# Attention of a fused attention and mixture-of-experts kernel: projections stored compactly and spread through DRAM, score products in four row groups

## The chip, the cores and the metric

The kernel runs on one core of a Trainium2 chip. The metric is the device time of one launch in microseconds (us). A core has TensorE (matrix products, into the PSUM memory), VectorE (DVE in the profile), ScalarE (ACT), GpSimd (POOL), SyncE (SP, whose queue starts most DMA transfers) and 16 DMA engines that move data between DRAM and the on-chip SBUF.

## The reference, cut to what matters

Two layers, each followed by a residual sum and a layer norm. The first is a differential attention over 32 samples of 256 tokens, with 128 channels and 16 heads. The second is a mixture of 8 experts beside a shared one; the change leaves its computation alone.

```
q1, q2, k1, k2 = x @ q1_w, x @ q2_w, x @ k1_w, x @ k2_w   # 16 heads of 8
v = x @ v_w                                               # 16 heads of 16
att1 = softmax(causal(q1 @ k1.T / sqrt(8)))
att2 = softmax(causal(q2 @ k2.T / sqrt(8)))
y = (att1 - lam * att2) @ v          # lam: one number for each head
y = (y - mean(y)) / sqrt(var(y) + 1e-5) * (1 - LAMBDA_INIT)   # over the 16 of a head
x = layernorm(x + y @ c_w)
x = layernorm(x + experts(x) + shared(x))
```

## The kernel before, in words

All operands of the products are 32-bit. A number is split into a part that TensorE's fast 32-bit format holds and a rest (`_hi` and `_lo`), and a product is the sum of three, as `product3` does (lines 594 to 599).

Attention works through its samples in halves of 8 heads (`o` counts them; `g` is the half within a sample; a half has two quads `q` of 4 heads). `m` is 0 or 1 for the two softmaxes, `u` the head within a quad. In a half:

- `project` (L601) makes four tiles of 128 rows by 512 (k and q of both quads). The weights are laid out so that each head has 32 rows, and the 8 channels stand in them three times. ScalarE rounds (`round_proj`, L345) and VectorE combines (`stack`, L450) so that the 32 rows hold the high and low parts in the order in which one product of 24 rows gives the full score.
- `spread` (L217, on SP's queue) copies each tile's four groups of 32 rows to the diagonals of a zeroed tile, `k_diag` or `q_diag`: 4 DMAs for a tile pair. With the block diagonal as one operand, a product of 128 rows gives the scores of one head.
- `max_scores` (L618): scores with queries on the rows, a causal mask added by a product, into one of three PSUM banks; VectorE takes the maximum of each row (`maximum`, L494). There are 12 such items in a half, `j` = 0 to 11.
- `shift` and `add_shift` (L659, L460): the maxima are transposed and added to `q_stack` as a 25th row, and `q_diag` is spread from it.
- `exp_scores` (L642): the scores again, with keys on the rows and the maximum subtracted by that row; ScalarE's exponential writes `probs` (512 wide, L372), GpSimd zeroes what the causal mask excludes (`mask`, L280).
- `attend` (L670): probabilities times values, a column of ones giving the denominators; ScalarE saves, TensorE transposes, VectorE scales each of the two softmaxes (`scale_y`, L465).

The order is written out by hand in one function `iteration` for each engine: the items of the maxima of one half stand beside the last 8 exponential items of the half before. Between them, in `iteration` of TensorE, stand the projections of the next half and `attend`. The tail of a sample (mean, variance and power of -0.5 on GpSimd, output projection, layer norm, store to `x1`) runs one sample behind. The feed-forward part begins when all of `x1` is stored (L994 is its first DMA).

Of the kernel before, what the change touches and what calls it, by code (L numbers as in the profile page):

```python
# [7 lines left out]
B, T, C = 32, 256, 128  # L8
# [5 lines left out]
OCT = QUADS // 2  # L14
UNITS = 4
ITEMS = 3 * UNITS
EARLY = 4
# [27 lines left out]
def build(nc, x, q1_w, q2_w, k1_w, k2_w, v_w, c_w, lambda_q1, lambda_k1, lambda_q2, lambda_k2,  # L45
          gate_w, gate_b, w1, b1, w2, b2, ws1, bs1, ws2, bs2, out):
    ctx = ExitStack()
    with ctx:
        def sb(name, shape, dt=F32):
            return ctx.enter_context(nc.sbuf_tensor(name, shape, dt))  # L50

        def sem(name):
            return ctx.enter_context(nc.semaphore(name))

        x1_dram = nc.dram_tensor("x1_dram", [P, B * NQT, C], F32, kind="Internal").ap()
        t = dict(x=x, q1_w=q1_w, q2_w=q2_w, k1_w=k1_w, k2_w=k2_w, v_w=v_w, c_w=c_w,
                 lambdas=(lambda_q1, lambda_k1, lambda_q2, lambda_k2), x1=x1_dram, out=out)
        banks = [ctx.enter_context(nc.psum_tensor(f"bank{i}", [P, 512], F32)) for i in range(8)]
        ident = sb("ident", [P, P])
        with ExitStack() as own:  # L60
            attention(nc, lambda n, s, d=F32: own.enter_context(nc.sbuf_tensor(n, s, d)), sem, banks, ident, t)
# [5 lines left out]
def attention(nc, sb, sem, banks, ident, t):  # L67


    ident_bf = sb("ident_bf", [P, P], BF16)  # L70
    causal = sb("causal", [P, P], BF16)
    w_raw = sb("w_raw", [P, 4, C])
    w_stack = sb("w_stack", [P, 4, QUADS, 4, 32])
    w_hi = sb("w_hi", [P, 4, QUADS, 4, 32], F32R)
    w_lo = sb("w_lo", [P, 4, QUADS, 4, 32], F32R)
    vw = sb("vw", [P, H * DV])
# [7 lines left out]
    pat_row = sb("pat_row", [1, 5, P])  # L84
    one = sb("one", [1, 1])
    pat = sb("pat", [P, 5])
    x_in = sb("x_in", [P, NQT, C])
# [3 lines left out]
    rounded = sb("rounded", [P, 4, 2 * T], F32R)  # L91
    q_stack = [sb(f"q_stack{i}", [P, 2, 2, T], F32R) for i in range(2)]
    k_stack = [sb(f"k_stack{i}", [P, 2, 2, T], F32R) for i in range(2)]

    q_diag = [sb(f"q_diag{i}", [P, 2, UNITS, 2 * T], F32R) for i in range(2)]
    k_diag = [sb(f"k_diag{i}", [P, 2, UNITS, 2 * T], F32R) for i in range(2)]
    maxima = sb("maxima", [P, NQT, 2, 2, P])
    v_aug = sb("v_aug", [P, NQT, H, 32])
    probs = [sb(f"probs{i}", [P, ITEMS, 512]) for i in range(2)]
    y_sb = sb("y_sb", [P, 2, 2, T])  # L100
    y_rden = sb("y_rden", [P, QUADS, 2, NQT, 4])
    y_norm = sb("y_norm", [P, 2, NQT, H, DV])
    y_diff = sb("y_diff", [P, NQT * H, DV])
    y_cent = sb("y_cent", [P, NQT * H, DV])
    y_sq = sb("y_sq", [P, NQT * H, DV])
    y_sum = sb("y_sum", [P, NQT * H])
    y_mean = sb("y_mean", [P, NQT * H])
    y_var = sb("y_var", [P, NQT * H])
    y_rstd = sb("y_rstd", [P, NQT * H])
# [7 lines left out]
    neg_half = sb("neg_half", [P, NQT * H])  # L117
    x1 = sb("x1", [P, NQT, C])

    max_bank, exp_bank, t_bank = (banks[0], banks[1], banks[4]), banks[2:4], banks[7]  # L120
    proj_bank = banks[5:7]
    x_bank = proj_bank[1]
    y_bank = (t_bank, max_bank[2])
    shift_bank = exp_bank
    yt_bank = ((proj_bank[0], t_bank), (t_bank, proj_bank[0]))


# [5 lines left out]
    pat_ready = sem("pat_ready")  # L133
    consts_ready = sem("consts_ready")
    x_in_loaded = sem("x_in_loaded")
# [4 lines left out]
    proj_ready = sem("proj_ready")  # L140
    round_done = sem("round_done")
    stack_done = sem("stack_done")
    diag_zeroed = sem("diag_zeroed")
    k_diag_in = [sem(f"k_diag_in{u}") for u in range(UNITS)]
    q_diag_in = [sem(f"q_diag_in{u}") for u in range(UNITS)]
# [5 lines left out]
    shift_done = sem("shift_done")  # L151
# [6 lines left out]
    y_scaled = sem("y_scaled")  # L158
    dve_step = sem("dve_step")
    waits_passed = sem("waits_passed")  # L160
    pool_step = sem("pool_step")
    z_counted = sem("z_counted")
    sum_done = sem("sum_done")
    diff_done = sem("diff_done")
    sq_done = sem("sq_done")
    var_done = sem("var_done")
    heads_done = sem("heads_done")
# [3 lines left out]
    z_done = sem("z_done")  # L171
    mv_done = sem("mv_done")
# [5 lines left out]
    tiled = lambda a: a.rearrange("b (t p) c -> b p t c", p=P)  # L178
    x_t = tiled(t["x"])
    LAM_SUM = 19  # L180

    def wait_apart(eng, s, value):


        eng.wait_ge(s, value)
        eng.sem_inc(waits_passed, 1)


    def wait(eng, s, value):
        if not isinstance(value, int) or value > 0:  # L190
            eng.wait_ge(s, value)

    def loop(eng, iteration):

        iteration(0, True, False)
        with eng.Fori(1, B - 1) as n:
            iteration(n, True, True)
        iteration(B - 1, True, True)
        iteration(B, False, True)

    blk = nc.Block()
    with blk as block:

        @block.sync
        def _(sp):
            sp.sem_inc(x1_stored, 16)
            sp.sem_inc(z_done, 1)
            for i, name in enumerate(("q1_w", "q2_w", "k1_w", "k2_w")):
                sp.dma_start(w_raw[:, i, :], t[name]).then_inc(weights_in, 16)
            sp.dma_start(vw[:], t["v_w"]).then_inc(weights_in, 16)  # L210
# [4 lines left out]
            sp.dma_start(x_in[:], x_t[0]).then_inc(x_in_loaded, 16)  # L215
# [9 lines left out]
            def store_x1(n):  # L225

                sp.wait_ge(x1_done, n - 1)
                sp.dma_start(t["x1"][:, bass.ds(NQT * (n - 2), NQT), :], x1[:]).then_inc(x1_stored, 16)

            sp.wait_ge(diag_zeroed, 4)  # L230
            sp.wait_ge(stack_done, 2)
            spread(k_stack, k_diag, k_diag_in, 0)

            def iteration(n, start, end):
                if end and not (isinstance(n, int) and n < 2):
                    store_x1(n)
                if start and (not isinstance(n, int) or n < B - 1):

                    sp.wait_ge(xT_ready, n + 1)
                    sp.dma_start(x_in[:], x_t[n + 1]).then_inc(x_in_loaded, 16)  # L240
                if end:

                    sp.wait_ge(z_done, n)
                    sp.dma_start(x_res[:], x_t[n - 1]).then_inc(x_res_loaded, 16)
                for g in range(OCT):
                    o = OCT * n + g
                    more = start and (g == 0 or not isinstance(n, int) or n < B - 1)
                    if start:
                        sp.wait_ge(shift_done, 2 * o + 2)
                        spread(q_stack, q_diag, q_diag_in, g)  # L250
                    if more:

                        sp.wait_ge(stack_done, 4 * (o + 1) + 2)
                        spread(k_stack, k_diag, k_diag_in, 1 - g)

            iteration(0, True, False)
            iteration(1, True, True)
            with sp.Fori(2, B - 1) as n:
                iteration(n, True, True)
            iteration(B - 1, True, True)  # L260
            iteration(B, False, True)
            store_x1(B + 1)
            sp.wait_ge(x1_stored, 16 * (B + 1))

        @block.gpsimd
        def _(pool):
# [3 lines left out]
            pool.wait_ge(setup_pool, 3)  # L270
# [4 lines left out]
            for d in (*q_diag, *k_diag):  # L275
                nc.gpsimd.memset(d[:].bitcast(F32), 0.0).then_inc(diag_zeroed, 1)
            pool.wait_ge(setup_pool, 5)
            nc.gpsimd.tensor_copy(ident_bf[:], ident[:]).then_inc(consts_ready, 1)

            def mask(o, g, items):  # L280

                for j in items:
                    wait_apart(pool, exp_done, ITEMS * o + j + 1)
                    if j % 3 == 2:
                        v = probs[g][:, j, :].rearrange("p (a q) -> p a q", q=P)
                    else:
                        v = probs[g][:, j, :].rearrange("p (a q) -> p a q", q=T)[:, :, 0:P]
                    nc.gpsimd.affine_select(out=v, in_=v, compare_op=ALU.is_ge, fill=0.0, base=0,  # L288
                                            pattern=[[0, v.shape[1]], [1, P]],
                                            channel_multiplier=-1).then_inc(masked, 1)  # L290

            bc = lambda a: a[:].unsqueeze(2).broadcast_to([P, NQT * H, DV])

            def centre_heads(n):

                wait_apart(pool, sum_done, n)
                nc.gpsimd.tensor_scalar(y_mean[:], y_sum[:], 1.0 / DV, None, ALU.mult).then_inc(pool_step, 1)
# [1269 lines left out]
```

## Time and profile before

| | |
|---|---|
| median of 3 runs | 1928.25 us (1924.2 to 1928.58) |
| the profiled execution | 1927.43 us |
| its span, first to last instruction | 1925.7 us |
| attention, until the feed-forward's first transfer | about 1325 us |
| TensorE busy | 1644.6 us (85%) |
| VectorE busy | 1372.9 us (71%) |
| ScalarE busy | 1096.7 us (57%) |
| GpSimd busy | 1057.8 us (55%) |

A busy share is of the whole span. The page also cuts the span into 40 slices with one digit each, in tenths. It gives for each group of instructions the busy time, the mean time of one, and the idle time before it with what ended that. Matrix products are pipelined, so the time from one start to the next is what they cost, and the mean of one is longer.

### The profile page before, as it was taken

To read this page: it belongs to the slowest core of one execution; us is meant where nothing else is said; L and a number is where in the kernel's file an instruction comes from. 1 tells how busy PE (TensorE), PEld (TensorE's weight loads), DVE (VectorE), ACT (ScalarE), POOL (GpSimd) and SP (SyncE) were. 2 spreads that over 40 slices of the span, in tenths; PEclk is the share of its full clock that TensorE was granted. 3 is DMA by queue.
4 is the path that set the end of the run, shared out by engine and by line. 5 is a ranking of instruction groups with operands and counts; after the bars stand their busy time and mean duration, and the time that the engine had idled before them with its cause. 6 is when DMAs were issued, how large, how long until landed. Compare 5 with 4: busy or idle time off the path is not lost. (4 is left out here: it accounts for less than half of the span.)

```text
span 1925.7 us, 44510 instructions
## 1 busy us (share of the span) xinstructions
PE 1644.6 (85%) x14195; PEld 1380.2 (72%) x14195; DVE 1372.9 (71%) x2994; ACT 1096.7 (57%) x1820; POOL 1057.8 (55%) x1400
## 2 busy tenths in 40 slices
PE   4999999999999999999999999983555659999940
PEld 4888888888888888888888888872444547777730
DVE  7777778787878788787878788762444456666655
ACT  1556555565656555565656565552444438888844
POOL 3365546554565546554565556553666644555566
PEclk9999999999999999999999999996788779999975
DMA  2223232222223232322223232324544455666626
GB/s 43 62 52 74 60 74 52 67 66 60 65 52 74 60 74 52 69 64 62 63 52 73 60 74 52 72 47 124 157 126 146 142 183 192 227 228 228 225 95 203
DMA packets 131670, 190.15 MB, mean 99 GB/s; under 512 B 17973, under 2 KB 77287, under 8 KB 125594
## 3 DMA queue, kind: packets, MB, share of 16 engines
q1 hardware_dynamic: 122522, 172.51, 32.8%
q0 software_dynamic: 9088, 16.94, 2.6%
q8 instruction: 26, 0.43, 0.1%
q14 instruction: 34, 0.28, 0.0%
HBM read 86.17 MB, written 37.92 MB: 64 GB/s over the span
## 5 line engine op out<-in xcount | busy, mean ns | idle before, releaser
L288 POOL TENSOR_SCALAR_AFFINE_SELECT probs<-probs 128x256 f32<-128x256 f32 (+1 forms) x768 | 370.0, 500 | 522.6 <-ACT probs L372 515.7
L372 ACT ACTIVATE probs<-bank 128x512 f32<-128x512 f32 x768 | 451.1, 597 | 165.6 <-PE bank L653 160.5
L505 DVE TENSOR_REDUCE maxima<-bank 128x2 f32<-128x512 f32 (+1 forms) x768 | 481.1, 684 | 23.1 <-PE bank L640 17.6
L653 PE MATMUL bank<-q_diag,k_stack 128*128 128x256 f32 (+1 forms) x2048 | 410.3, 307 | 13.3 <-ACT probs L372 12.9
L631 PE MATMUL bank<-k_diag,q_stack 128*128 128x256 f32 (+1 forms) x2048 | 372.7, 291 | 5.5 <-DMA k_diag<-k_stack 3.1
L653 PEld LDWEIGHTS bank<-q_diag,k_stack 128*128 128x128 f32 x2048 | 300.0, 194 | 25.1 <-issue 16.3
L631 PEld LDWEIGHTS bank<-k_diag,q_stack 128*128 128x128 f32 x2048 | 299.0, 192 | 23.2 <-DVE maxima L505 9.1
L1409 DVE TENSOR_TENSOR h_lo<-h,h_hi 128x512 fp32r<-128x512 f32 x220 | 158.5, 721 | 176.2 <-ACT h_hi L1218 176.1
L640 PE MATMUL bank<-causal,ident_bf 128*128 128x256 bf16 (+1 forms) x768 | 246.3, 321 | 0.0
L1140 POOL DMA_INDIRECT y_dram<-y_row,xin x156 | 153.5, 984 | 137.3 <-DVE y_row L1367 95.4
L684 PE MATMUL bank<-probs,v_aug 128*32 128x256 f32 (+1 forms) x4096 | 195.3, 332 | 1.5 <-POOL probs L288 1.5
L349 ACT ACTIVATE rounded<-bank,pat 128x512 fp32r<-128x512 f32 x128 | 99.5, 777 | 152.0 <-PE bank L599 152.0
L597 PE MATMUL bank<-xT_hi,w_lo 128*128 128x256 f32 x512 | 168.9, 330 | 9.6 <-DVE k_stack L456 7.2
L309 POOL TENSOR_TENSOR y_mean<-y_rstd,neg_half 128x32 f32<-128x32 f32 x32 | 174.9, 5466 | 2.7
L357 ACT ACTIVATE y_sb<-bank 128x512 f32<-128x512 f32 x128 | 76.6, 598 | 168.9 <-PE bank L684 168.9
L463 DVE TENSOR_TENSOR q_stack<-bank,q_stack 128x512 fp32r<-128x512 f32 x128 | 82.5, 686 | 125.1 <-PE bank L666 125.1
L1119 POOL DMA_INDIRECT xs_dram<-rec,slot_i x128 | 131.0, 1023 | 67.3 <-issue 39.0
L684 PEld LDWEIGHTS bank<-probs,v_aug 128*32 128x32 f32 x4096 | 115.8, 110 | 66.1 <-issue 12.7
L456 DVE SCALAR_TENSOR_TENSOR q_stack<-bank,pat,rounded 128x512 fp32r<-128x512 f32 x128 | 93.8, 751 | 78.2 <-ACT rounded L352 78.2
L599 PE MATMUL bank<-xT_hi,w_hi 128*128 128x256 f32 x512 | 145.0, 283 | 0.0
L598 PE MATMUL bank<-xT_lo,w_hi 128*128 128x256 f32 x512 | 145.0, 283 | 0.0
L1218 ACT ACTIVATE h_hi<-h 128x512 fp32r<-128x512 f32 x220 | 139.1, 632 | 7.0
(207 smaller groups left out, 3042.4 us busy)
## 6 DMA issues: line engine op xcount, KB each, us to landing
w_block<-w_dram SPq DMA_DIRECT2D x39, 1024.0 KB, 5.0
k_diag<-k_stack SPq DMA_DIRECT2D x256, 128.0 KB, 2.3
q_diag<-q_stack SPq DMA_DIRECT2D x256, 128.0 KB, 2.4
xin<-xs_dram SPq DMA_DIRECT2D x39, 260.0 KB, 4.6
rec<-x_dram SPq DMA_DIRECT2D x16, 512.0 KB, 6.5
w_dram<-fw_stage SPq DMA_DIRECT2D x8, 1024.0 KB, 6.1
w_block<-y_dram SPq DMA_DIRECT2D x16, 512.0 KB, 4.2
x_in<-in_attn_x SPq DMA_DIRECT2D x32, 128.0 KB, 2.2
```

The source lines that it names most:

```text
L288: nc.gpsimd.affine_select(out=v, in_=v, compare_op=ALU.is_ge, fill=0.0, base=0, pattern=[[0, v.shape[1]], [1, P]], channel_multiplier=-1). ...
L309: nc.gpsimd.tensor_tensor(y_mean[:], y_rstd[:], neg_half[:], ALU.pow).then_inc(pool_step, 1)
L372: nc.scalar.activation(probs[g][:, j, :], exp_bank[j % 2][:], ACT.Exp, scale=SCALE).then_inc(exp_done, 1)
L505: nc.vector.reduce_max(dst, src, AX.X).then_inc(max_done, 1)
L597: mm(dst, a_lo, b_hi, start=first, stop=False, skip_group_check=True)
L598: mm(dst, a_hi, b_lo, start=False, stop=False, skip_group_check=True)
L631: mm(bank[:, at:at + w], q_stack[g][:, a, m, qt * P:(qt + 1) * P], k_diag[g][:, a, u, m * T:m * T + w], start=(k == 0), stop=False, skip_g ...
L640: mm(dst, ident_bf[:], mask, start=False, stop=True, skip_group_check=True).then_inc(max_ready, 1)
L653: last = mm(bank[:, at:at + w], k_stack[g][:, a, m, kt * P:(kt + 1) * P], q_diag[g][:, a, u, m * T + q0:m * T + q0 + w], start=(k == 0), s ...
L684: last = mm(y_bank[q][32 * u:32 * u + 32, m * T + q0:m * T + q0 + w], v_aug[:, kt, 4 * quad + u, :], rhs, start=(kt == 0), stop=(kt == 1))
L1140: nc.gpsimd.indirect_dma_start(y_dram[:], bass.IndirectOffsetOnAxis(ap=x[:, k, C:C + 1].bitcast(I32), axis=0), y_row[b % 2][:, k, :], None ...
L1409: nc.vector.tensor_sub(h_lo[c % 4][:], h[c % 4][:], h_hi[c % 4][:]).then_inc(lo_done, 1)
```

## The change: what it does

The feed-forward part computes as before. Attention is written anew:

- A sample is handled whole, in 12 slots; there are `B + 4` iterations, all written out (no loops on the engines). In slot `s` of iteration `i` TensorE computes two items of maxima of sample `i` and two items of exponentials of sample `i - 1`.
- `project` makes only two tiles of 128 by 512 for a sample (q and k), with no repeated rows. ScalarE writes `part_hi`, VectorE `part_lo`.
- `spread` stores three of them (hi, lo, hi for k, say) as three blocks of 128 rows in the DRAM tensor `parts_dram`, waits until all have landed, and reads them back with four DMAs, one for each `u`, into rows `32u` to `32u + 23` of `q_stack` or `k_stack`. There are three buffers of each.
- Score products read 24 rows (25 for exponentials) of one of four row groups, and the four groups are taken in turn. There are no block diagonals.
- Maxima are transposed to 16 rows (`shift`), saved by ScalarE and sent by a DMA into the rows 24 of the four groups.
- One ScalarE exponential covers two banks (1024 wide), and one pair of banks holds them.
- The values' weights have each head's mean taken off beforehand, so the mean of y is zero. The two softmaxes are combined by a ratio of denominators (`combine`), and the first denominator goes into epsilon (`variance`).

The parts of SP, ScalarE, VectorE and TensorE follow in this order:

```diff
-            def spread(stacks, diags, arrived, g):
-                for u in range(UNITS):
-                    r = slice(32 * u, 32 * u + 32)
-                    sp.dma_start(diags[g][r, :, u, :].bitcast(F32),
-                                 stacks[g][r].rearrange("p a m t -> p a (m t)").bitcast(F32)
-                                 ).then_inc(arrived[u], 16)
...
+    parts_dram = nc.dram_tensor("parts_dram", [2, 2, 3, P, 2 * T], F32, kind="Internal").ap()
...
+            def spread(n, j):
+                part = parts_dram[n % 2, j]
+                for r in range(3):
+                    sp.wait_ge(*((part_done, 2 * n + j + 1) if r == (1, 2)[j] else (part_hi_done, 2 * n + j + 1)))
+                    sp.dma_start(part[r], (part_lo if r == (1, 2)[j] else part_hi)[j][:].bitcast(F32)
+                                 ).then_inc(parts_out[j], 16)
+                sp.wait_ge(parts_out[j], 48 * (n + 1))
+                wait(sp, exp_ready, 2 * SLOTS * (n - 2))
+                rows = part.rearrange("r (u d g) x -> u r d g x", u=UNITS, g=QUADS)
                 for u in range(UNITS):
+                    sp.dma_start((q_stack, k_stack)[j][n % 3][32 * u:32 * u + ROWS].bitcast(F32), rows[u]
+                                 ).then_inc(stack_in[n % 3], 16)
+            def send_shift(n, o):
+                sp.wait_ge(shift_saved, 2 * n + o + 1)
+                sp.dma_start(q_stack[n % 3][ROWS:P:32, 2 * o:2 * o + 2, :].bitcast(F32), shift_rows[o][:].bitcast(F32)
+                             ).then_inc(shift_in[o], 16)
...
+            for i in range(B + 4):
+                for s in range(SLOTS):
...
+                    if s == 2 and live(i - 1):
+                        send_shift(i - 1, 1)
+                    if s == 6 and live(i + 1):
+                        spread(i + 1, 0)
+                    if s == 8 and live(i):
+                        send_shift(i, 0)
+                    if s == 8 and live(i + 1):
+                        spread(i + 1, 1)
...
+            for i in range(B + 4):
+                for s in range(SLOTS):
+                    if live(i - 1):
+                        exponential(i - 1, s)
...
+                    if s == 5 and live(i + 1):
+                        high_part(i + 1, 0)
+                    if s == 7 and live(i + 1):
+                        high_part(i + 1, 1)
...
+                    if s == 6 and live(i + 1):
+                        low_part(i + 1, 0)
+                    if s == 8 and live(i + 1):
+                        low_part(i + 1, 1)
...
+            def scores(n, s):
...
+                c = 2 * (SLOTS * n + s)
+                if live(n):
+                    if s == 0:
+                        pe.wait_ge(stack_in[n % 3], 16 * 8 * (n // 3 + 1))
+                    wait(pe, max_done, c - 1)
+                if live(n - 1):
+                    if j == 0:
+                        pe.wait_ge(shift_in[o], 16 * n)
+                    wait(pe, exp_done, SLOTS * (n - 1) + s)
...
+            for i in range(B + 4):
+                for s in range(SLOTS):
+                    if live(i) or live(i - 1):
+                        scores(i, s)
+                    if s == 0 and live(i - 2):
+                        attend(i - 2, 2)
+                        transpose_y(i - 2, 1)
...
+                    if s == 4 and live(i + 1):
+                        project(i + 1, 0)
+                    if s == 6 and live(i + 1):
+                        project(i + 1, 1)
+                    if s == 8 and live(i - 1):
+                        attend(i - 1, 0)
+                    if s == 10 and live(i - 1):
+                        attend(i - 1, 1)
+                        transpose_y(i - 1, 0)
```

In `rows` the outermost dimension of the DRAM side has 3 elements (`r`), with 64 KB behind each; the SBUF side has 24 partitions of 8 KB.

## Rows read from the trace of the kernel before

**Rows 1.** The page: span, busy time by engine, and the granted clock in 40 slices.

```profile
span 1925.7 us, 44510 instructions
PE 1644.6 (85%) x14195; PEld 1380.2 (72%) x14195; DVE 1372.9 (71%) x2994; ACT 1096.7 (57%) x1820; POOL 1057.8 (55%) x1400
PE   4999999999999999999999999983555659999940
PEclk9999999999999999999999999996788779999975
```

**Rows 2.** Busy time of each engine in stretches: start:end, length, engines, clock, DMA share, GB/s.

```profile
400.00:800.00 400.00, 385.01 (x3846) 332.40 (x3844) 318.11 (x696) 237.07 (x388) 217.86 (x324) 1.00 0.28 65
1280.00:1330.00 50.00, 22.04 (x209) 15.65 (x201) 12.83 (x56) 10.30 (x18) 25.18 (x36) 0.68 0.10 24
```

**Rows 3.** Groups of instructions by line and shape, 400 to 1200 us: count | busy, mean ns | idle before.

```profile
L372 ACT ACTIVATE probs<-bank 128x512 f32<-128x512 f32 x492 | 289.2, 597 | 106.5 <-PE bank L653 103.2
L352 ACT ACTIVATE rounded<-bank,pat 128x512 fp32r<-128x512 f32 x82 | 56.4, 688 | 25.5 <-PE bank L599 24.4
```

**Rows 4.** TensorE in order of time: start, length from first start to last end, line, count.

```profile
702.77 0.61 PE L631 MATMUL bank<-k_diag,q_stack 128*128 128x128 f32 x4
703.22 0.39 PE L640 MATMUL bank<-causal,ident_bf 128*128 128x512 bf16 x1
...
703.68 0.40 PE L631 MATMUL bank<-k_diag,q_stack 128*128 128x256 f32 x2
703.92 0.28 PE L640 MATMUL bank<-causal,ident_bf 128*128 128x256 bf16 x1
...
710.84 1.51 PE L684 MATMUL bank<-probs,v_aug 128*32 128x256 f32 x32
712.28 1.09 PE L666 MATMUL bank<-ident,maxima 128*128 128x128 f32 x8
```

**Rows 5.** VectorE in order of time, around one sample's heads.

```profile
718.80 0.49 DVE L478 TENSOR_TENSOR y_norm<-bank,y_rden 128x128 f32<-128x128 f32 x2
719.20 0.25 DVE L470 RECIPROCAL y_rden<-bank 128x16 f32<-128x16 f32 x1
...
721.21 0.69 DVE L529 TENSOR_REDUCE y_sum<-y_diff 128x32 f32<-128x512 f32 x1
...
727.96 3.07 DVE L505 TENSOR_REDUCE maxima<-bank 128x2 f32<-128x512 f32 x5
```

**Rows 6.** SP's queue in order of time: the issue of DMAs.

```profile
714.29 2.55 SPq L221 DMA_DIRECT2D q_diag<-q_stack  x4
716.97 2.59 SPq L221 DMA_DIRECT2D k_diag<-k_stack  x4
```

**Rows 7.** DMA issues of the page: count, KB each, median us from issue to landing.

```profile
w_block<-w_dram SPq DMA_DIRECT2D x39, 1024.0 KB, 5.0
k_diag<-k_stack SPq DMA_DIRECT2D x256, 128.0 KB, 2.3
x_dram<-x SPq DMA_DIRECT2D x32, 128.0 KB, 1.7
out<-y_row SPq DMA_DIRECT2D x16, 256.0 KB, 2.5
```

**Rows 8.** DMA in 40 slices, 1650 to 1700 us: busy tenths of 16 engines, and GB/s.

```profile
DMA  7799214998166992179971669922999712998216
GB/s 121 256 419 359 103 52 118 413 386 283 56 98 249 426 383 85 52 105 419 389 290 43 95 249 400 383 99 62 128 374 386 303 66 89 295 403 332 107 52 105
```

**Rows 9.** DMA packets: 1322 to 1325 us (one store), 1325.6 to 1329.4 (L994 to L1002).

```profile
DMA packets 144, 0.13 MB, mean 44 GB/s; under 512 B 16, under 2 KB 144, under 8 KB 144
...
DMA packets 468, 0.09 MB, mean 23 GB/s; under 512 B 317, under 2 KB 468, under 8 KB 468
```

**Rows 10.** TensorE, GpSimd and SP at the two ends of attention, in order of time.

```profile
24.86 0.58 PE L597 MATMUL bank<-xT_hi,w_lo 128*128 128x256 f32 x1 [2.35 <-DVE xT_lo L488]
...
1309.60 5.46 POOL L309 TENSOR_TENSOR y_mean<-y_rstd,neg_half 128x32 f32<-128x32 f32 x1
...
1325.55 0.34 SPq L994 DMA_DIRECT2D gate_w<-in_ffn_gate_w  x1
```

More of the change, by code:

```diff
@@ L83, in attention @@
     neg_lam = sb("neg_lam", [P, H])
[L84 to L87, printed above, removed]
+    minus = sb("minus", [UNITS, QUADS, 2 * T])
+    neg_half = sb("neg_half", [P, NQT * H])
+    x_in = [sb(f"x_in{i}", [P, NQT, C]) for i in range(2)]
     x_res = sb("x_res", [P, NQT, C])
@@ L139, in attention @@
     xT_saved = sem("xT_saved")
[L140 to L145, printed above, removed]
+    part_ready = sem("part_ready")
+    part_hi_done = sem("part_hi_done")
+    part_done = sem("part_done")
+    stack_in = [sem(f"stack_in{i}") for i in range(3)]
     v_ready = sem("v_ready")
@@ L225, in store_x1 @@
[L225 to L263, printed above, removed]
+            sp.dma_start(x_in[1][:], x_t[1]).then_inc(x_in_loaded[1], 16)
+            sp.wait_ge(setup_pool, 4)
+            for i in range(3):
+                sp.dma_start(k_stack[i][ROWS:P:32].bitcast(F32), minus[:]
+                             ).then_inc(minus_in, 16)
@@ new lines, in _ @@
+            low_x(0)
+            low_part(0, 0)
+            low_part(0, 1)
+            low_x(1)
+            for i in range(B + 4):
+                for s in range(SLOTS):
+                    if s == 6 and live(i + 1):
+                        low_part(i + 1, 0)
+                    if s == 8 and live(i + 1):
+                        low_part(i + 1, 1)
+                    if s == 10 and live(i + 2):
+                        low_x(i + 2)
+                    if live(i):
+                        maximum(i, s, 0)
+                        maximum(i, s, 1)
+                    if s == 0 and live(i - 4):
+                        aggregate(i - 4)
+                        add_eps(i - 4)
+                    if s == 1 and live(i - 2):
+                        combine(i - 2, 1)
+                    if s == 3 and live(i - 2):
+                        combine(i - 2, 2)
+                    if s == 4 and live(i - 4):
+                        normalize(i - 4)
+                    if s == 5 and live(i - 2):
+                        combine(i - 2, 3)
+                    if s == 7 and live(i - 2):
+                        variance(i - 2)
+                    if s == 10 and live(i - 3):
+                        residual(i - 3)
+                    if s == 11 and live(i - 3):
+                        count(i - 3)
+                    if s == 11 and live(i - 1):
+                        combine(i - 1, 0)
@@ L599, in product3, with turn_x @@
                 return mm(dst, a_hi, b_hi, start=False, stop=True, skip_group_check=True)
-            def project(o, g, j):
-                quad = 2 * g + j % 2
-                bank, m0 = proj_bank[j % 2], (2 if j < 2 else 0)
-                wait(pe, stack_done, 4 * o + j - 1)
+            def turn_x(n):
+                pe.wait_ge(x_in_loaded[n % 2], 16 * (n // 2 + 1))
+                wait(pe, nT_saved, n - 4)
+                if n == 1:
+                    pe.wait_ge(xT_saved, 1)
+                for k in range(NQT):
+                    last = nc.tensor.transpose(m_bank[:, k * P:(k + 1) * P], x_in[n % 2][:, k, :], ident[:])
+                last.then_inc(xT_ready, 1)
@@ new lines, in shift @@
+            def shift(n, o):
+                pe.wait_ge(max_done, 2 * (SLOTS * n + 6 * (o + 1)))
+                if o == 0:
+                    wait(pe, v_saved, upto(n + 1))
+                else:
+                    wait(pe, z_done, n - 2)
+                for k in range(NQT):
+                    last = nc.tensor.transpose(n_bank[0:4 * UNITS, k * P:(k + 1) * P],
+                                               maxima[n % 2][:, k, o].rearrange("p u g m -> p (u g m)"), ident[:])
+                last.then_inc(shift_ready, 1)
@@ L696, in transpose_y @@
+            def transpose_y(n, g):
+                pe.wait_ge(y_saved, QUADS * n + g + 1)
+                if g == 0:
+                    wait(pe, xT_saved, upto(n + 3))
+                else:
+                    pe.wait_ge(combined, QUADS * n + g)
+                for k in range(4):
+                    last = nc.tensor.transpose(m_bank[:, k * P:(k + 1) * P], y_sb[g % 2][:, k * P:(k + 1) * P],
+                                               ident[:])
                 last.then_inc(yt_ready, 1)
-            transpose_x(0)
```

772 lines of the change are left out of this document (335 added, 437 removed).

## The prediction

> **What bounds the kernel now.** I read the page first [rows 1]: TensorE is busy 85% of the span, VectorE 71%, and the TensorE line holds nines over the first 26 slices, which are attention. The window over the middle of attention says it more sharply: TensorE 385 of 400 us, VectorE 318, ScalarE 237, all at granted clock 1.00 [rows 2]. So TensorE is the bound. The group of exponentials gives the pace: 492 in 800 us, 24 to a sample, so 39.0 us a sample [rows 3]. DMA is used at 0.28 there and nobody waits long for it. The first projection starts at 24.9 us and the feed-forward's first DMA at 1325.6 [rows 10]; the remaining 600 us of the span don't change.
>
> **The change on the compute engines.** TensorE loses 36 of its 48 projection products and the shift's 16 transposes become 4. VectorE loses `stack` and `add_shift`.
>
> VectorE, for a sample: 24 maxima at 3.07/5 = 0.61 us each [rows 5] are 14.7. `combine` is six small dependent operations; the old chain from reciprocal to scaling takes 0.96 us (about 0.25 + 0.5 + 0.5 less overlaps, [rows 5]), so I take 1.6 each, 6.4 for four. Two `low_part` at 0.69 and some 3.6 of residual, statistics and variance make 5.0. Sum 26.1 us, or 2.2 a slot.
>
> ScalarE and TensorE are now tied: one pair of banks holds the exponentials, so the products of slot s+1 wait for the exponential of slot s. No row shows 1024 wide; the bounds are one and two times the 597 ns of 512 [rows 3], and I take 1.05, near the upper. The products of a slot number 8 to 12. Now a pair of weight load and product costs 0.11 to 0.12 us whether 128 or 256 wide (four in 0.45, two in 0.24 [rows 4]). In four row groups it costs at most that, and at least a quarter, 0.03; the nearest row is `attend`, which uses four column groups: 32 in 1.44 us, 0.045 each (710.84 to 712.28 [rows 4]). I take 0.06. Then 0.6 us of products, 1.05 and two handovers of 0.15 give 1.95 a slot, and four slots that hold an `attend` and its transposes (1.9) are about 0.7 longer. With VectorE's own 2.2 I take 2.3 us a slot, ends 2.0 and 2.9 (products at the old 0.12): 28 us a sample, ends 24 and 35. That is what the change could give if its data came in time.
>
> A page of the Trainium skill, "TensorE: Matmul & The Clock Gate", section "Part 3: Packing small matmuls", has four row tiles measured at 3.07 times one. By that a pair would cost 0.04 us and a sample 26 us; it doesn't touch what follows.
>
> GpSimd's masks are 12 wider ones, some 9 us, beside the 5.46 us power [rows 10]: 18 us in all, hidden.
>
> **The change on the DMA side.** This is where I put the bound. Slot 0 of iteration i+1 waits for all eight row transfers of sample i+1 (`stack_in`), and they start only after work of iteration i.
>
> How long does one take? Each of the eight moves 192 KB. A load over 128 rows leaves 16 small completion packets, one for each DMA engine: the store of x1 has 144 packets, 128 of data and 16 [rows 9]. The six loads L994 to L1002 leave 317 packets under 512 bytes. 256 are the 32-byte rows of the two gate tensors; the other 61 are 16+16+16 for three loads of 32 rows or more and 4+1+8 for those of 4, 1 and 8 rows. So a transfer runs on as many engines as its outer dimension allows. Here the outer dimension is 3 on the DRAM side and 24 on the SBUF side. No row shows unequal sides; the ends are 3 engines (both sides cut alike) and 12 (the SBUF side alone). I take 3, since an engine's share must be whole on both sides: 64 KB for each of three engines, the same three every time.
>
> 64 KB an engine is what a `w_block` load has, 1024 KB over 16: 5.0 us from issue to landing [rows 7]. The next 64 KB behind it on the same engines: at the peak 426 GB/s over 16 engines it is 2.5 us [rows 8]; the step from 128 KB in 2.3 us to 1024 KB in 5.0 us [rows 7] is 56 KB in 2.7, so 3.1. I take 2.7. Four in a row: 5.0 + 3 x 2.7 = 13.1 us.
>
> The Trainium skill, "DMA: Bandwidth & Descriptors", section "Why a DMA increments its semaphore by 16 and not by 1", says that the largest count up to 16 that divides both outer dimensions is used, and on SP's queue the lowest-numbered engines. By this rule k is 3 and always the same engines; the 61 packets agree with the first half, no row shows the second.
>
> **The chain of one iteration**, from slot 0 at t = 0 with slots of 2.3 us:
> - `low_part(i+1, 0)` stands at slot 6 on VectorE: done at 13.8 + 1.2 = 15.0.
> - SP issues the two remaining stores (0.6 us each, from four in 2.55 [rows 6]); 256 KB land 2.5 us after issue [rows 7]: 18.1.
> - four row transfers, 13.1: 31.2.
> - `send_shift(i, 0)` and the second part's three stores are issued at about 22 to 24, but their shares on the three busy engines stand behind the row transfers. 3 x 16 KB there take 1.9: 33.1.
> - SP has waited for these; four more row transfers, 13.1: 46.2.
>
> So a sample takes 46 us, of which TensorE has nothing to do for some 17. Ends: 2.0 us slots and 2.5 for 64 KB give 43; 2.9 and 3.1 give 52. After such a gap TensorE also restarts at a lower clock (0.68 in the window where it waits, [rows 2]), which is in the upper end. What is queued behind SP's wait: `send_shift`, `x_in`; behind TensorE's wait: the exponentials of the sample before and both `attend`s, so ScalarE, VectorE and GpSimd all idle with it.
>
> **The sum.** The setup keeps VectorE's chain before the first product: 25 us. Then project, split and store 5.6 (30.6), rows 13.1, stores 1.9, rows 13.1: slot 0 of the first sample at about 58 us. 31 iterations of 46 are 1426. The last sample has no transfers behind it: 28. Its exponentials alone: 12 x 1.8 = 22. Its tail, with the 5.46 us power on the path, over three near-empty iterations: 20. Attention ends at 1554, where it now ends at 1326. So the span is 1926 + 228 = 2154 and the time 1.7 more, 2156. The profiled execution (1927.43) is within 0.1% of the median, so it stands. I say 2155; with the ends of 43 and 52 us it is 2060 to 2340.
>
> **The rivals.**
> - *A: the row transfers spread over 12 or more engines.* Then each is about as quick as 128 KB now, 2.3 [rows 7]. Chain: 18.1; row issues until 20.6; `send_shift` at 21.4 (slot 8 on ScalarE); stores 22.0 + 1.2 + 2.5 = 25.7; four issues 1.9 + 2.4: 30. First slot 0 at 41, so 41 + 31 x 30.5 + 70 = 1057, less 1326, gives 1657. It decides from the number of engines: at 6 engines (1.3 us for 32 KB) the chain is about 38 and nothing is won or lost. For it speaks only that no row shows unequal outer sizes. Chance 0.22.
> - *B: three engines, but other ones for each transfer.* The four go side by side: 6.9 us instead of 13.1, a chain of 33.4 and 1750. Nothing in the rows speaks against it. Chance 0.09.
> - *C: row groups don't run at the same time, or the mask product between them costs a drain.* Slots of 2.9 and 35 us a sample. Beside A this is 1790; beside my forecast it is hidden behind the DMA chain. Counted in the others' ranges, with 0.03 of A's.
> - *D: later stores pass the row transfers*, so that the second part's rows follow the first's without a gap: 18.1 + 1.5 + 8 x 2.7 = 41, at 2.5 us 39. Near the break-even: 1890 to 1990. Chance 0.04.
>
> Break-even: (1326 - 58 - 70)/31 = 38.6 us a sample.
>
> **Chances and range.** My forecast 0.62, A 0.22, B 0.09, D 0.04 (some of it within 0.3%), 0.03 for anything else, half of it faster. A run of this kernel can tell some 0.3%. Faster 0.34, same 0.02, slower 0.64. The range for 8 in 10 must reach into A: 1630 to 2330 leaves out the upper end of my case and the lower half of A. The forecast's own range is 2060 to 2340.
>
> **What would show it.** Right: the row transfers take over 5 us to land and the last of a sample over 13 after the first's issue; 24 data packets and 3 completion packets each; DMA share in attention under 0.25 although it is the bound; TensorE's wait on the transfers of `q_stack` or `k_stack` at each slot 0, 10 to 20 us long; TensorE busy under 70% in attention and clock under 1.00. Slots within an iteration at 2.0 to 2.9 us show the compute side. Wrong: transfers that land in 2.5 us, exponentials evenly spaced without a gap, a sample in 28 to 33 us.

## The result and the profile after

The changed kernel takes 2267.76 us (median, 2266.88 to 2269.07), the kernel before 1928.41 beside it. The ratio is 1.177, 95% interval 1.175 to 1.179. The forecast was 2155, its own range 2060 to 2340. It lies 113 us low.

The page after: span, busy time by engine with its share and count, then 40 slices in tenths, and the group of exponentials (count, busy us, mean ns, idle before and its releaser).

```profile
span 2266.7 us, 30790 instructions
PE 1411.1 (62%) x10601; PEld 890.3 (39%) x10601; DVE 1118.5 (49%) x2790; ACT 896.2 (40%) x1340; POOL 912.0 (40%) x885
PE   1566555656655666665567666556855566999960
PEclk9978777787777687777777777777767778999985
L354 ACT ACTIVATE probs<-pair 128x1024 f32<-128x1024 f32 x384 | 393.5, 1025 | 1032.5 <-PE pair L621 1032.3
```

Against [rows 1], 3600 products and 234 us of TensorE's busy time are gone, and VectorE lost 254 us and ScalarE 200. Every engine works less and the span is 341 us longer. The nines of TensorE's line in attention have become fives and sixes. No engine is a bound any more. Over the middle of attention:

```profile
400.00:800.00 400.00, 247.51 (x2195) 142.20 (x2187) 191.33 (x504) 137.24 (x188) 142.55 (x131) 0.74 0.20 72
```

TensorE 248 of 400 us (385 in [rows 2]), clock 0.74 instead of 1.00, and the DMA engines at 0.20 instead of 0.28. The thing that holds the kernel up looks idle as well. The waits, 400 to 1200 us, tell who it is (engine, line, what it waited for: total us, times, longest):

```profile
ACT probs L354 <- PE pair L621: 524.3, 178, 18.3
...
DVE maxima L445 <- PE pair L632: 402.8, 103, 16.8
...
PE pair L613 <- DMA k_stack<-parts_dram: 240.8, 16, 18.3
...
SPq L221 <- ACT shift_rows L339: 313.2, 28, 18.5
SPq L215 <- DMA parts_dram<-part_lo: 149.9, 16, 11.0
```

ScalarE and VectorE show the larger totals, but they wait for TensorE. TensorE waits for the row transfers once a sample: 16 times in 800 us, 15.1 us each. This is the line to follow. SP's queue over one iteration (start, us, line, issue):

```profile
754.94 0.34 SPq L209 DMA_DIRECT2D parts_dram<-part_hi  x1
756.92 0.32 SPq L209 DMA_DIRECT2D parts_dram<-part_lo  x1
757.29 0.64 SPq L209 DMA_DIRECT2D parts_dram<-part_hi  x1
759.70 2.88 SPq L215 DMA_DIRECT2D q_stack<-parts_dram  x4
763.11 0.59 SPq L221 DMA_DIRECT2D q_stack<-shift_rows  x1
763.76 1.54 SPq L209 DMA_DIRECT2D parts_dram<-part_hi  x2
765.34 0.43 SPq L209 DMA_DIRECT2D parts_dram<-part_lo  x1
775.08 3.21 SPq L215 DMA_DIRECT2D k_stack<-parts_dram  x4
```

And TensorE at slot 0 of this iteration and of the next (in brackets the idle time before, and what ended it):

```profile
738.51 0.58 PE L613 MATMUL pair<-k_stack,q_stack 24*128 24x256 f32 x1 [15.22 <-DMA k_stack<-parts_dram]
...
739.77 2.79 PE L666 MATMUL pair<-probs,v_aug 128*32 128x512 f32 x16
742.49 1.12 PE L676 MATMUL pair<-ident,y_sb 128*128 128x128 f32 x4
743.54 0.58 PE L613 MATMUL pair<-k_stack,q_stack 24*128 24x256 f32 x1
...
787.86 0.58 PE L613 MATMUL pair<-k_stack,q_stack 24*128 24x256 f32 x1 [11.58 <-DMA k_stack<-parts_dram]
```

Beside the forecast chain, counted from slot 0 at 738.51:

| step | forecast | measured |
|---|---|---|
| the last operand of the first part ready, its store issued | 15.0 | 18.4 |
| q rows issued | 18.1 | 21.2 |
| k rows issued | 33.1 | 36.6 |
| next slot 0 | 46.2 | 49.4 |

The period is 49.4 us here and 49.3 on average over the 31. Three of four legs are within 0.4 us. The first is 3.4 too long.

How many engines carry a row transfer? The packets from 776.5 to 789 us, four k row transfers and two loads of 128 KB:

```profile
DMA packets 653, 1.06 MB, mean 85 GB/s; under 512 B 44, under 2 KB 556, under 8 KB 556
```

The two loads leave 16 small completion packets each [rows 9], 32 in all. The other 12 belong to four transfers, three each. The page of the Trainium skill used in the prediction ("DMA: Bandwidth & Descriptors", "Why a DMA increments its semaphore by 16 and not by 1") gives 3 for outer dimensions of 3 and 24; the trace agrees, with 12 packets for four transfers.

### The profile page after: what moved, and what is told of

Same layout as the page of the kernel before. It is cut to its first block and busy times, and to the rows that moved or that the text cites. A ratio compares the mean times of both kernels' runs of the same rounds, so it can differ in the third digit from the quotient of the medians.

```text
span 2266.7 us, 30790 instructions
## 1 busy us (share of the span) xinstructions
PE 1411.1 (62%) x10601; PEld 890.3 (39%) x10601; DVE 1118.5 (49%) x2790; ACT 896.2 (40%) x1340; POOL 912.0 (40%) x885
## 5 line engine op out<-in xcount | busy, mean ns | idle before, releaser
L445 DVE TENSOR_REDUCE maxima<-pair 128x2 f32<-128x512 f32 (+1 forms) x768 | 493.6, 684 | 828.3 <-PE pair L632 827.7
L354 ACT ACTIVATE probs<-pair 128x1024 f32<-128x1024 f32 x384 | 393.5, 1025 | 1032.5 <-PE pair L621 1032.3
L272 POOL TENSOR_SCALAR_AFFINE_SELECT probs<-probs 128x512 f32<-128x512 f32 (+1 forms) x384 | 300.9, 789 | 1058.9 <-ACT probs L354 1057.9
L613 PE MATMUL pair<-k_stack,q_stack 24*128 24x256 f32 (+1 forms) x2048 | 252.8, 347 | 567.7 <-DMA k_stack<-parts_dram 505.3
L613 PEld LDWEIGHTS pair<-k_stack,q_stack 24*128 24x128 f32 x2048 | 175.5, 218 | 680.7 <-DMA k_stack<-parts_dram 521.4
L666 PE MATMUL pair<-probs,v_aug 128*32 128x512 f32 (+1 forms) x2048 | 268.7, 657 | 23.8 <-DVE part_lo L429 22.0
L621 PE MATMUL pair<-q_stack,k_stack 25*128 25x128 f32 (+1 forms) x2048 | 252.6, 350 | 5.5 <-ACT probs L354 5.4
L632 PE MATMUL pair<-causal,ident_bf 128*128 128x256 bf16 (+1 forms) x768 | 205.4, 356 | 0.0
L285 POOL TENSOR_TENSOR y_rstd<-y_veps,neg_half 128x32 f32<-128x32 f32 x32 | 173.7, 5428 | 26.1 <-DVE y_veps L477 26.1
L621 PEld LDWEIGHTS pair<-q_stack,k_stack 25*128 25x128 f32 x2048 | 173.4, 220 | 9.1 <-ACT probs L354 5.3
L553 PE MATMUL pair<-xT_hi,w_lo 128*128 128x256 f32 x128 | 51.9, 405 | 46.8 <-DVE part_lo L429 45.8
```

The lines of the kernel that those rows point to most:

```text
L285: nc.gpsimd.tensor_tensor(y_rstd[:], y_veps[:], neg_half[:], ALU.pow).then_inc(y_rstd_done, 1)
L354: nc.scalar.activation(probs[s // 6][:, s % 6].rearrange("p b q -> p (b q)"), exp_pair[:].rearrange("p b q -> p (b q)"), ACT.Exp, scale=SC ...
L445: nc.vector.reduce_max(dst, src, AX.X).then_inc(max_done, 1)
L613: mm(max_bank[(c + b) % 3][:, a * w:(a + 1) * w], q[r, g, at:at + P], k[r, g, m * T:m * T + w], start=(a == 0), stop=False, skip_group_che ...
L621: last = mm(exp_pair[:, b, a * w:(a + 1) * w], k[r, g, at:at + P], q[r, g, at:(m + 1) * T], start=(a == 0), stop=(a == (3 if both else 1)) ...
L632: mm(dst, ident_bf[:], causal[:].unsqueeze(1).broadcast_to([P, dst.shape[1], P]), start=False, stop=True, skip_group_check=True).then_inc( ...
```

## The experiments

**1. Eight outer rows (x1_outer8), and four (x2_outer4).** Do the few engines make the chain? One word changes the order in which DRAM is walked:

```
-rows = part.rearrange("r (u d g) x -> u r d g x", ...)   # outer 3 x 8
+rows = part.rearrange("r (u d g) x -> u d r g x", ...)   # outer 8 x 3
```

> The changed kernel with one word moved: the 24 rows of a group are read in the order (d, r) instead of (r, d), so the outermost count of the DRAM side is 8 and not 3; bytes, number of transfers and results are the same. Theory (engines): a row transfer runs on 3 engines because of that count; with 8, an engine's share falls from 64 to 24 KB, eight transfers of a part take about 6 us from first issue to last landing instead of 13.3, nothing stands in the way of the second part's stores, and a sample takes 33 us (30 to 36) instead of 49.5: about 1760 us (1680 to 1860). Each transfer then leaves 8 completion packets. Rival (serial steps): the chain is long because SP issues and waits one step after the other, not because of the number of engines; then the sample stays above 46 us and the time above 2150 us. Rival (shape of the DRAM reads): the finer interleaving of the source makes the transfers slower, over 2268 us.

Measured 1923.06 us, ratio 0.999 (0.997 to 1.001): the whole loss of 340 us is gone with this word. But it is 163 us above the expectation and outside its range. Packets of the same four transfers and two loads (724.6 to 735 us), then SP's queue and TensorE in order of time:

```profile
DMA packets 673, 1.07 MB, mean 102 GB/s; under 512 B 64, under 2 KB 576, under 8 KB 576
```

```profile
713.19 0.32 SPq L209 DMA_DIRECT2D parts_dram<-part_lo  x1
...
715.83 2.72 SPq L215 DMA_DIRECT2D q_stack<-parts_dram  x4
720.18 0.58 SPq L221 DMA_DIRECT2D q_stack<-shift_rows  x1
720.80 0.92 SPq L209 DMA_DIRECT2D parts_dram<-part_hi  x2
721.76 0.47 SPq L209 DMA_DIRECT2D parts_dram<-part_lo  x1
724.67 2.72 SPq L215 DMA_DIRECT2D k_stack<-parts_dram  x4
...
734.19 0.57 PE L613 MATMUL pair<-k_stack,q_stack 24*128 24x256 f32 x1 [4.78 <-DMA k_stack<-parts_dram]
```

64 = 32 + 4 x 8: eight engines each. The data packets are as before: 97 of 8 KB or more in both windows (653 - 556 and 673 - 576), so the size of the pieces is not what changed. The second part's stores now land in 2.9 us after the last issue (9.7 before). But slot 0 comes at 734.19, 9.5 us after the k rows' issue where I had put about 6. The period is 38.6 us on average (33 expected): the first leg is 17.6 here too (slot 0 was at 695.62), `send_shift` waits until 24.6, and eight engines need 9.5 us for four times 192 KB, with the two loads beside them.

> As x1_outer8, but each row transfer is cut in two of 12 rows with 4 outermost elements: 16 transfers of 96 KB for a sample instead of 8 of 192. Theory (engines): four engines carry 192 KB a part each, against 256 KB on three before and 96 KB on eight in x1; a part takes about 10 us, a sample 43 us (41 to 45), and the time is about 2060 us (2000 to 2130), between the two. Rival (serial steps): eight issues of some 0.7 us for a part instead of four make the chain longer, so slower than 2268 us.

2150.16 us (ratio 1.117), 45.8 us a sample. Four engines lie between three and eight, but above both expected ranges. The edit also makes eight transfers of four, whose issue takes 5.05 us instead of 2.9; its cost is not told apart from that of the engines.

**2. A warm TensorE (x3_warm).** The first leg's excess lies mostly in slot 0: 5.03 us from its first product to slot 1's, with `attend` 2.79 us long. Is that the clock after the gap? TensorE gets 50 products to do before its wait for the rows (its wait for the maxima moves ahead of them).

```
+if s == 0 and n > 0:
+    for _ in range(50): mm(max_bank[c % 3], ident_bf, causal x4, start=True, stop=True)
 pe.wait_ge(stack_in[n % 3], ...)
```

> The changed kernel with 50 extra products of 512 columns that TensorE makes before its wait for the row transfers at slot 0 of each sample; their result is overwritten. They fill some 11 us of the gap of 12 to 15. Theory (clock): VectorE's low part of the first projection is done 18.4 us after slot 0 instead of the 15.0 forecast because TensorE restarts at half its clock after the gap; with the gap filled it comes at 15 to 16 us, a sample takes 46.5 us (46 to 48) and the time is 2175 us (2160 to 2230). Rival (handovers): the slots are slow because each waits for the exponential and the maxima of the slot before; then nothing changes, 2268 us within 0.5%, or it gets slower.

2249.53 us, ratio 1.169 (1.165 to 1.172), 18 us less. TensorE in order of time:

```profile
731.56 0.38 PE L618 MATMUL pair<-k_stack,q_stack 24*128 24x256 f32 x1 [4.94 <-DMA k_stack<-parts_dram]
...
732.54 2.79 PE L671 MATMUL pair<-probs,v_aug 128*32 128x512 f32 x16
```

Neither expectation came true. In this sample the first products are quick (0.38 against 0.58), `attend` is not: 2.79 as before, granted clock 0.58 from 731.5 to 735. An idle stretch of 4.94 us still stood between the extra products and slot 0. The first leg fell from 18.4 to 17.4.

But the samples of this run differ, and that answers the question. Here are `attend`'s products (L671) alone in two stretches, each from the first product of slot 0 to that of slot 1 (length, busy, weight loads, then clock, DMA share, GB/s):

```profile
289.49:294.53 5.04, 2.79 (x16) 0.60 (x16) 0.50 0.01 3
338.78:341.56 2.78, 1.50 (x16) 0.42 (x16) 1.00 0.02 6
```

The same slot takes 5.04 us at the lower level of the clock and 2.78 at the upper, the same `attend` 2.79 and 1.50, and the first leg is 18.4 in the one sample and 15.9 in the other. Four samples of the run had slot 0 wholly at the upper level; TensorE had stood idle for 0 to 1.8 us before them. So the clock is worth 2.5 of the first leg's 3.4 us, and the extra products mostly did not hold it up.

**3. The round trip left out (x4_stacks_once).** Stores and row transfers only for the first three samples; later scores use the operands of these.

```
+if n >= 3: return            # spread(): nothing sent
-wait(act, parts_out[j], 48 * n)      +... 48 * min(n, 3))   # high_part()
-if s == 0:                   # TensorE's wait for the rows
+if s == 0 and n < 3:
```

> The changed kernel without the stores and row transfers of samples 3 to 31: their scores use the operands of samples 0 to 2 (the output is therefore not the reference's). The projections and their splitting stay. It measures what the compute engines take when nothing waits for the stacks. Theory (the chain through DRAM alone makes the gap): a sample takes 28 us (24 to 33), the time is about 1600 us (1500 to 1750), TensorE's clock in attention is back near 1.00, and VectorE is the busiest or close to it. Rival (the compute order is slow too, whatever the transfers): over 36 us a sample, time over 1850 us.

1770.27 us in the profiled execution (granted clock 0.857) and 1811.19 in the other (0.801), above the expected 1500 to 1750 and below the rival's. A sample takes 30.6 to 34.2 us, 32.3 on average (samples 3 to 30). The compute side is thus worth about 32 us, not the 28 of the forecast, and the clock is 0.87 from 400 to 800 us and not near 1.00. Two of its waits there:

```profile
ACT probs L356 <- PE pair L623: 192.7, 137, 4.1
...
PE pair L555 <- DVE part_lo L431: 18.3, 12, 1.5
```

ScalarE still waits for each slot's products, 1.4 us at a time, as the tie between the two says. The second line is new to me: the second projection waits for VectorE's subtraction of the first, since both parts use one bank.

**4. Who holds the second part's stores (x5_actq)?** Their last one lands 9.7 us after its issue. Is it SyncE's queue, or the three engines? The three stores move to ScalarE's queue.

```
-for r in range(3):                              # SyncE
+for r in range(3 if j == 0 or n == 0 else 0):
+# ScalarE, slot 8: wait for the part, act.dma_start(part[r], ...) x3
```

> Row transfers keep their 24 outer rows (three engines each). Changed alone: the second part's three stores are issued from ScalarE's queue at slot 8 instead of from SyncE's queue behind the q row transfers. Theory one (the stores are held up by the twelve row transfers in front of them on the engines that SyncE's queue uses, and by SyncE's own wait for the first leg): the k row transfers are issued some 3 to 4 us earlier, the period falls from 49.4 to 45 to 47 us and the time to 2130 to 2190 us. Rival (the q row transfers themselves occupy the three engines until about the same moment, and the k rows only start behind them): period 49, time 2268 us, no change.

2238.97 us, ratio 1.164 (1.162 to 1.166): 29 us less, where theory one had 80 to 140 and the rival none. DMA issues, 690 to 750 us (count, KB each, median us to landing), and the two queues:

```profile
parts_dram<-part_lo SPq DMA_DIRECT2D x2, 256.0 KB, 2.1
parts_dram<-part_lo ACTq DMA_DIRECT2D x2, 256.0 KB, 11.6
```

```profile
694.85 2.86 SPq L215 DMA_DIRECT2D q_stack<-parts_dram  x4
...
698.86 0.47 ACTq L388 DMA_DIRECT2D parts_dram<-part_lo  x1
...
709.78 2.83 SPq L215 DMA_DIRECT2D k_stack<-parts_dram  x4
```

On a queue of its own, the store still takes 11.6 us, and the k rows are issued 14.9 us after the q rows (15.4 before). The rival is right in the main: another queue does not free the store. That fits engines which serve both queues, and a store that is finished only when its shares on the three busy ones are; with eight engines it landed in 2.9 us (experiment 1).

**5. One iteration later (x6_lag3, x7_lag8, x10_lag8_again).** If the chain's latency is the matter and not the traffic, the scores can start later. They and all behind them run one iteration further behind the projections; four buffers instead of three.

```
-wait(sp, exp_ready, 2 * SLOTS * (n - 2))       +... (n - 3))
-q_stack[n % 3], k_stack[n % 3], v_aug[n % 3]   +... [n % 4]
-if live(i - 1): exponential(i - 1, s)          +if live(i - 2): exponential(i - 2, s)
-for i in range(B + 4)                          +for i in range(B + 5)
```

> Row transfers keep their 24 outer rows (three engines each); the scores and all behind them run one iteration later behind the projections, with a fourth buffer of the stacks and of the values. Theory (the round trip over DRAM is a chain of latencies that a sample's first slot waits for, and the three engines themselves would carry 8 x 192 KB in less than an iteration): the wait at slot 0 is gone, 31 to 33 us per sample, about 1850 us. Rival (the throughput of three engines is the bound): at least 45 us per sample, 2150 us or more.

1799.53 us, ratio 0.935 (0.931 to 0.939), and 33.5 us a sample, still with three engines for each transfer. The bandwidth of three engines was not the bound; the wait for one sample's chain was. Over 400 to 800 us TensorE's waits for row transfers are gone from the profile, and only a shorter one for a DMA is left:

```profile
PE pair L613 <- DMA q_stack<-shift_rows: 37.8, 16, 4.4
```

The maxima's rows are sent behind the row transfers. With eight engines as well (x7) this wait is gone too.

> Both edits: eight outer rows instead of 24 (eight engines a transfer) and the scores one iteration later. Theory (latency chain, then bound by the slots' own work as in the run that left the round trip out): 30.6 to 32 us per sample, about 1800 us, faster than both kernels. Rival (the transfers' traffic itself costs the engines something, or another wait takes its place): 36 us per sample or more, 1950 us or more.

1770.67 us; 1767.69 when run again:

> The kernel with both edits once more, in more rounds, to give its ratio to the kernel before with an interval: 0.905 to 0.925, that is 1740 to 1780 us, at 30.7 us per sample. If 30.7 us per sample was a reading of one profiled run at a high granted clock alone, the ratio is over 0.93.

The ten executions lie between 1701.6 and 1774.8 us and their granted clocks between 0.806 and 0.861, so no interval for the ratio is given; the median, 1769.5, is 0.92 of 1924, and every one is below every one of the kernel before. The window and the queue (x7, 1725.06 us at clock 0.858):

```profile
400.00:800.00 400.00, 342.63 (x3321) 204.50 (x3318) 290.25 (x770) 209.97 (x287) 214.10 (x198) 0.87 0.35 110
```

```profile
707.65 0.34 SPq L209 DMA_DIRECT2D parts_dram<-part_hi  x1
...
738.37 0.42 SPq L209 DMA_DIRECT2D parts_dram<-part_hi  x1
```

30.7 us from this store to the next, but that is a quick stretch: over samples 3 to 30 it is 30.3 to 35.9, on average 32.5 (34.0 in the profiled execution of x10, at clock 0.826). With no transfers at all it was 32.3 (experiment 3). The DMA engines are at 0.35, and their traffic costs the other engines nothing that shows.

**6. Row groups: the order (x8_byhead), the place (x9_onegroup).** What do the "four row groups in turn" give? On the kernel of experiment 5, first the order alone, then the place alone.

```
-for a, _, kind, b, u in sorted(parts):
+for a, _, kind, b, u in sorted(parts, key=lambda p: (p[1], p[0])):     # x8_byhead

-r = slice(32 * u, 32 * u + ROWS)                                       # x9_onegroup
+r = slice(0, ROWS)                      (exponentials: ROWS + 1)
```

> The kernel with both edits, its score products ordered so that products of one row group follow each other instead of taking the four groups in turn. Theory (products of different row groups run side by side, 0.055 us each, and 0.11 us each when one group's follow each other): 0.5 to 0.9 us more per slot, 6 to 11 us more per sample, 190 to 340 us more in all than with both edits alone. Rival (the products stand beside ScalarE's exponentials and VectorE's maxima, which set a slot's length): no change.

1755.8 us (1750.4 to 1769.6), inside the spread of the kernel it was made from (1701.6 to 1774.8): nothing like the theory's 190 to 340 more. A small cost is not excluded, since at the same clock of 0.86 that kernel took 1702 and 1725 and this one 1750 and 1753. The reason is in the trace. The program has, for one slot, four products of L613 in one group, two of L621 in the next, four of L613, two of L621; the trace has (and, first, the first product and the first mask product of another such slot):

```profile
604.79 0.32 PE L613 MATMUL pair<-k_stack,q_stack 24*128 24x128 f32 x1
...
605.40 0.61 PE L632 MATMUL pair<-causal,ident_bf 128*128 128x512 bf16 x2
...
616.21 0.29 PE L613 MATMUL pair<-k_stack,q_stack 24*128 24x128 f32 x1 [0.24 <-ACT probs L354]
616.22 0.38 PE L621 MATMUL pair<-q_stack,k_stack 25*128 25x256 f32 x1
616.23 0.32 PE L613 MATMUL pair<-k_stack,q_stack 24*128 24x128 f32 x1
616.24 0.38 PE L621 MATMUL pair<-q_stack,k_stack 25*128 25x256 f32 x1
```

All four groups start within 0.03 us, though in the program three more products of the first group stand before the second one's. So products of another row group start ahead of earlier ones, and the twelve take 0.61 us (604.79 to 605.40). Neither the theory nor the rival had it: the products still run side by side.

> The kernel with both edits, in which all score products, of the maxima and of the exponentials, read their operands in the first row group (partitions 0 to 24), so that no two of them can run side by side; the heads of the other three groups are not computed, the number and the size of all instructions is unchanged. Theory (what makes the products cheap is the placing in different row groups, whatever their order in the program): 8 to 12 products a slot at 0.11 us each instead of 0.055, 0.45 to 0.65 us more a slot, 5 to 8 us more a sample, 1770 + 170 to 250 = 1940 to 2020 us. Rival (a slot's length is set by the exponentials and maxima, and TensorE's extra time lies in its waits): under 1800 us.

2389.41 us, ratio 1.240 (1.234 to 1.246): some 620 us above the kernel with four groups, two and a half times the theory's upper end. TensorE in order of time, one slot of 12 products at the lower level of the clock and one at the upper, and the window:

```profile
701.75 0.47 PE L613 MATMUL pair<-k_stack,q_stack 24*128 24x128 f32 x1
...
704.50 1.03 PE L632 MATMUL pair<-causal,ident_bf 128*128 128x512 bf16 x2
...
709.22 0.32 PE L613 MATMUL pair<-k_stack,q_stack 24*128 24x128 f32 x1
...
710.74 0.60 PE L632 MATMUL pair<-causal,ident_bf 128*128 128x512 bf16 x2
```

```profile
400.00:800.00 400.00, 385.83 (x1953) 269.61 (x1950) 173.84 (x456) 123.79 (x168) 124.99 (x115) 0.61 0.20 64
```

Twelve products now follow each other: 1.52 us at the upper clock (0.127 each), 2.75 at the lower. With four groups such a slot's products take 0.61 us (above), and 1.05 at the lower clock. At the upper clock that is 0.9 us more in each of 256 slots, and 0.7 in the 128 slots of 8 products (1.16 against 0.44): some 320 us in all. The rest goes with the granted clock: 0.61 against 0.87, which stretches all of TensorE's work, now the bound at 386 of 400 us. Why the clock is lower here, no run tells (below).

## Why the prediction was right, and where it missed

- **Three engines, always the same.** Right: 3 completion packets each rule out rival A (12 or more), and experiment 1 takes the loss away by the order of the rows, and with it the number of engines, alone. Rival B (other engines each time; the four would overlap and take 6.9 us) is out by the time: the k rows of a sample have landed 12.8 us after their first issue, 13.1 forecast.
- **The stores behind the row transfers.** Right, 15.4 against 15.0 us, and rival D (they pass) is out. Experiment 4 sharpens it: a queue of their own does not bring them forward.
- **The first leg.** This step failed in size: 18.4 us against 15.0, though inside its end (six slots of 2.9 and 1.2 are 18.6). The restart at a lower clock was "in the upper end" of the range instead of in the sum, although `attend`, the longest TensorE work of a slot, stands in slot 0. It is worth 2.5 us (experiment 2; and in x7, where no wait stands before it, slot 0 is 2.8 us in samples 3 to 30 and the leg 15.9). The other 0.9 lies in slot 6: the store is issued 2.3 us after the slot's first product, where 1.2 was forecast for the operand. The six slots before it are right at the upper clock, 13.5 us in x7 against 13.8.
- **The sum.** 31 iterations of 49.3 instead of 46 are 102 us more. First slot 0 at 49.4 instead of 58: the setup has fewer operations and the first store goes at 17.9, when I had kept the old 25 us of setup: 9 less. From the last slot 0 (1577.5) to the end of attention it is 87 instead of 70: 17 more. 1554 + 102 - 9 + 17 = 1664, and the feed-forward's first DMA stands at 1664.83. From there it is 602 us to the end (600 before). So the two ends of attention missed in opposite ways, which is luck.
- **The compute side.** 28 us a sample forecast, about 32 shown (experiment 3), inside its ends of 24 and 35; the DMA chain hid the error here. The 1024-wide exponential is 1025 ns (1.05 forecast), and eight products start in 0.44 us, 0.055 each (0.06 forecast, 704.81 to 705.25). What was too low are slots 6, 8 and 10, with the wait for the shared bank, `attend` and the output projection: 4.4, 4.7 and 3.8 us on average in x7, the others 1.8 to 2.9. The sign that the prediction gave for this side, slots of 2.0 to 2.9 us, thus did not hold for all. From the 3.07 times in the section "Part 3: Packing small matmuls" of the Trainium skill's page "TensorE: Matmul & The Clock Gate" the prediction's estimate was 0.04 us; experiment 6 shows 0.127 against 0.051 for the same slot, 2.5 times.
- **Rival A's price.** No run has 12 engines, so its 1657 is not tested. With six the prediction had nothing won or lost; the runs have that with eight (1923 us). The chain of A has the same error in the first leg, and its 2.4 us for four row transfers were taken from 128 KB alone, without asking what four of 192 KB do behind each other (9.5 us on eight engines). The break-even of 38.6 us a sample fits: experiment 1 has 38.6 and makes no difference. There too its two ends nearly cancel: first slot 0 at 38.5 instead of 58, and 85 us behind the last one instead of 70.

## What to carry to other kernels

Before a transfer with few outer rows goes on a chain, count the engines that carry it (the small completion packets show it) and multiply its time by how many follow each other. Reordering the dimensions so that more engines share the work cost one word here and took 340 us off. When every engine and the DMA are far from busy, look for the wait that occurs once per iteration, and ask whether its consumer can run one iteration later: here that turned 2268 us into 1800 with the slow transfers left as they were. A store that touches all engines ended late while three of them were busy, on either queue: 9.7 and 11.6 us from issue to landing instead of 2.1.

## What was not expected of the hardware

- The order of products over row groups in the program hardly matters: they start ahead of each other across groups (616.21 to 616.24 for four groups written one behind another). The place does: with all products in one group the kernel is 620 us slower.
- TensorE's clock isn't told by its busy time. 385 of 400 us busy at 1.00 in [rows 2], 386 of 400 at 0.61 in x9_onegroup, and 0.87 in the runs with four groups, with transfers (x7) or without (x4). What sets it here stays open: no run takes apart what these kernels have and the one before hasn't.
- 192 KB transfers on eight engines don't take a fraction 3/8 of the time on three: four of them take 9.5 us against 12.8, with the same two loads behind them. What limits them stays open.
